# Four-layer MoE kernel: gate rows spread by broadcast loads from DRAM instead of selection products

**Profile.** The page is one execution under the profiler, slowest core; times in us unless marked ns, Lnnn a source line. Parts: engine busy times, 40 slices in busy tenths (PEclk is TensorE's granted clock), DMA queues, the critical chain, the costliest instruction groups (busy, mean ns, idle before and its releaser), DMA issues. The chain is left out here.

```text
span 1394.7 us, 18985 instructions
## 1 busy us (share of the span) xinstructions
PE 1207.5 (87%) x6034; PEld 930.7 (67%) x6034; DVE 989.3 (71%) x1885; ACT 628.1 (45%) x1136; POOL 327.1 (23%) x282
## 2 busy tenths in 40 slices
PE   0989999999999999868369899999965999999984
PEld 0666767676767676646138688888864777777763
DVE  6768696969687877452586965555545789999885
ACT  1123434353524344433174445555643565655552
POOL 3121323223131413030315243333312111111000
PEclk9989999999999999968659999999987999999997
DMA  4321222121212020100202211111024222222100
GB/s 133 121 62 61 61 76 61 46 91 46 76 59 77 24 68 24 68 16 0 87 17 106 91 61 61 42 49 61 1 66 101 69 63 65 69 74 79 35 16 31
DMA packets 55593, 84.09 MB, mean 60 GB/s; under 512 B 13005, under 2 KB 45789, under 8 KB 51189
## 3 DMA queue, kind: packets, MB, share of 16 engines
q1 hardware_dynamic: 48608, 75.12, 17.6%
q10 hardware_dynamic: 6932, 8.30, 1.8%
HBM read 74.75 MB, written 8.65 MB: 60 GB/s over the span
## 5 line engine op out<-in xcount | busy, mean ns | idle before, releaser
L1462 DVE TENSOR_TENSOR hid_lo<-hid,hid_hi 128x512 fp32r<-128x512 f32 x128 | 94.5, 743 | 96.4 <-ACT hid_hi L1373 96.2
L1315 PE MATMUL bank<-w2hi,hid_hi 128*128 128x256 f32 x512 | 130.4, 287 | 4.3 <-ACT hid_hi L1373 4.3
L1957 PE MATMUL bank<-hc_part,taps 128*128 128x512 f32 x504 | 134.1, 411 | 0.0
L1372 ACT ACTIVATE hid<-bank 128x512 f32<-128x512 f32 x128 | 76.4, 597 | 127.7 <-PE bank L1298 127.7
L1315 PE MATMUL bank<-w2lo,hid_hi 128*128 128x256 f32 x512 | 128.8, 284 | 0.0
L413 ACT ACTIVATE hid<-bank 128x512 f32<-128x512 f32 x64 | 38.1, 596 | 190.8 <-PE bank L747 185.4
L747 PE MATMUL bank<-hg_part,wproj 128*128 128x512 f32 x384 | 114.8, 434 | 8.5 <-DVE hg_part L586 4.3
L1957 PEld LDWEIGHTS bank<-hc_part,taps 128*128 128x128 f32 x504 | 94.6, 193 | 23.6 <-issue 3.2
L1315 PEld LDWEIGHTS bank<-w2hi,hid_hi 128*128 128x128 f32 x512 | 98.2, 192 | 15.4 <-ACT hid_hi L1373 7.6
L747 PE MATMUL bank<-du_part,wfc 128*128 128x512 f32 x384 | 106.1, 418 | 0.3 <-DVE mean_r L603 0.3
L747 PE MATMUL bank<-xa_part,w 128*128 128x512 f32 x384 | 100.8, 402 | 4.5 <-DVE xa_part L723 4.2
(11 more groups left out here) (262 smaller groups left out, 2673.4 us busy)
## 6 DMA issues: line engine op xcount, KB each, us to landing
w1raw<-in_L_ffn_w SPq DMA_DIRECT2D x8, 1024.0 KB, 5.5
w2raw<-in_L_ffn_w SPq DMA_DIRECT2D x8, 1024.0 KB, 4.9
w1e<-in_L_ffn_w SPq DMA_DIRECT2D x8, 1024.0 KB, 4.8
w2e<-in_L_ffn_w SPq DMA_DIRECT2D x8, 1024.0 KB, 4.8
places_b<-places SPq DMA_DIRECT2D x32, 256.0 KB, 4.7
xc<-in_xp SPq DMA_DIRECT2D x32, 129.0 KB, 2.2
xu<-in_xp SPq DMA_DIRECT2D x32, 128.0 KB, 2.2
xd<-in_xp SPq DMA_DIRECT2D x32, 128.0 KB, 2.3
```

What stands on the lines that cost most here:

```text
L1315: nc.tensor.matmul(sums_of(place, i), hid_hi[:, g % 2, i * P:(i + 1) * P], wpart[:, c, :], start=c == 0 and i % 2 == 0 and wpart is w2hi, ...
L1372: nc.scalar.activation(hid[:, g % 2, :], bank[g % 2][:], ACT.Gelu_apprx_tanh)
L1462: nc.vector.tensor_tensor(hid_lo[:, g % 2, :], hid[:, g % 2, :], hid_hi[:, g % 2, :].bitcast(F32), ALU.subtract).then_inc(lo_ready, 1)
L1957: return nc.tensor.matmul(out, lhsT, rhs, start=start, stop=stop)
```

**Old kernel.**

| what | value |
|---|---|
| time, median of 3 | 1400.22 us |
| profiled execution: time, span | 1396.55 us, 1394.7 us |
| TensorE busy | 1207.5 us (87%) |
| VectorE busy | 989.3 us (71%) |
| selection products | 64, one per expert and pair |
| the stretch 311 to 331 us (one steady body): TensorE, VectorE busy | 17.75 us, 18.27 us of 20 |
| the stretch 331 to 345 us (same body): TensorE, VectorE busy | 13.96 us, 12.79 us of 14 |
| the stretch 272 to 295 us (the expert of layer 1): TensorE, VectorE busy | 22.96 us, 17.71 us of 23 |

**Computes.**

```python
# layer 0: mixture of 8 experts, the best two of each token weigh in
router_logits = x @ w_gate.T
topk_vals, topk_idx = jax.lax.top_k(router_logits, 2)
router_weights = softmax(topk_vals)
gates = zeros((T, 8)).at[arange(T)[:, None], topk_idx].add(router_weights)
hmid = gelu(einsum('th,eih->tei', x, w_fc))
y = einsum('tei,ehi->teh', hmid, w_proj)
out = einsum('teh,te->th', y, gates)
# layer 1: a linear map per sequence, layer norm, attention matrix, one expert per pair, next_w, gelu
# layer 2: low-rank adapter, top-k tokens per expert
# layer 3: adapter, layer norm, and an 8-bit feed-forward part; its hidden values are scaled by
scale = 127.0 / clip(max(abs(h), axis=-1), 1e-5)
```

**Patch.** The gates stay in fp32. They are transposed to 8 rows, ahead of the per-sequence linear map of layer 1 on TensorE, copied to SBUF by ScalarE and stored to a DRAM scratch tensor by SyncE. SyncE then loads the row of each expert to all 128 partitions, 256 KB each, into a ring of three buffers, and `gated` multiplies by a buffer in SBUF instead of by PSUM. SyncE issues experts 0 to 2 right after the store, experts 3 and 4 after the store of x2, and experts 5 to 7 after the store of `pt`. The five VectorE steps of the bf16 split, the 64 selection products and the waits around them go. In layer 3 the pieces of the maximum have 2, 3 and 3 chunks instead of 2, 4 and 2.

```diff
+            def store_gates(n):
+                if not is_first(n):
+                    sp.wait_ge(hg_ready, PARTS * E * n)
+                sp.wait_ge(gt_ready, n + 1)
+                sp.dma_start(scratch["places"][bass.ds(n, 1), :, :, :].rearrange("o q e n -> e (o q) n"),
+                             gt[:, :].rearrange("e (q n) -> e q n", q=Q)).then_inc(gt_stored, 16)
+                sp.wait_ge(gt_stored, 16 * n + 16)
+
+            def spread_gate(n, e):
+                if e >= GR:
+                    sp.wait_ge(hg_ready, PARTS * (E * n + e - GR) + 1)
+                sp.dma_start(gb[:, e % GR, :].rearrange("p (q n) -> p q n", q=Q),
+                             scratch["places"][bass.ds(n, 1), :, e, :].to_broadcast([P, Q, S])).then_inc(gb_in[e % GR], 16)
...
+                if n is not None:
+                    store_gates(n)
+                    for e in range(GR):
+                        spread_gate(n, e)
                 if l is not None:
-                    store(l)
-                if n is not None:
+                    store_x2(l)
+                if n is not None:
+                    for e in range(GR, 5):
+                        spread_gate(n, e)
+                if l is not None:
+                    store_probs(l)
+                if n is not None:
+                    for e in range(5, E):
+                        spread_gate(n, e)
                     load_subjects(n)
                     load_expert(n)
...
             def gated(n, e):
                 dve.wait_ge(h0_ready, E * n + e + 1)
-                dve.wait_ge(gb_done, E * n + e + 1)
-                nc.vector.tensor_tensor(hid0[:, e % 2, :], hid0[:, e % 2, :], bank[2][:], ALU.mult).then_inc(hg_ready, 1)
+                dve.wait_ge(gb_in[e % GR], 16 * (len(range(e % GR, E, GR)) * n + e // GR + 1))
+                nc.vector.tensor_tensor(hid0[:, e % 2, :], hid0[:, e % 2, :], gb[:, e % GR, :], ALU.mult).then_inc(hg_ready, 1)
...
-            def gate0(n, e):
-                mm(bank[2][:], sel24[:, e, :], gt[:], True, True).then_inc(gb_done, 1)
-
             def expert0(n, e):
-                pe.wait_ge(hg_ready, PARTS * (E * n + e) + 1)
-                if e + 1 < E:
-                    gate0(n, e + 1)
...
+                if n is not None:
+                    pe.wait_ge(gp_ready, n + 1)
+                    for i in range(TILES):
+                        m = nc.tensor.transpose(bank[3][0:E, i * P:(i + 1) * P], gates[:, i, :], ident[:])
+                    m.then_inc(gt_done, 1)
                 if j is not None:
...
-                if n is not None:
-                    pe.wait_ge(gt_ready, n + 1)
-                    if l is not None:
-                        pe.wait_ge(ttt_ready, l + 1)
-                        pe.wait_ge(sd_ready, l + 1)
-                    gate0(n, 0)
                 if j is not None:
-
+                    if n is not None:
+                        pe.wait_ge(gt_ready, n + 1)
...
-            PARTS = (slice(0, 2), slice(2, 6), slice(6, HC))
+            PARTS = (slice(0, 2), slice(2, 5), slice(5, HC))
```

More of the change, by code:

```diff
@@ L95, in layers_0_and_1 @@
         ident, ones, lora_bt = keep["ident"], keep["ones"], keep["lora_bt"]
-        identb = sb("identb", [P, P], BF16)
         mean_w = sb("mean_w", [P, P])
         mean_r = sb("mean_r", [P, P], F32R)
-        sel24 = sb("sel24", [3 * E, E, P], BF16)
         iota8 = sb("iota8", [P, E])
@@ L146, in layers_0_and_1 @@
         gates = sb("gates", [P, TILES, E])
-        rest = sb("rest", [P, TILES, E])
-        gp = sb("gp", [P, TILES, 3 * E], BF16)
-        gt = sb("gt", [3 * E, N], BF16)
+        gt = sb("gt", [E, N])
+        GR = 3
+        gb = sb("gb", [P, GR, N])
         hid0 = sb("hid0", [P, 2, N])
-        sel24f = hid0[0:3 * E, :, :].rearrange("p a n -> p (a n)")
         hg_part = sb("hg_part", [P, 2, 2, N], F32R)
@@ L207, in layers_0_and_1 @@
         h0_done = sem("h0_done")
-        gb_done = sem("gb_done")
+        gt_stored = sem("gt_stored")
+        gb_in = [sem(f"gb_in{i}") for i in range(3)]
         h0_ready = sem("h0_ready")
@@ L249, in layers_0_and_1 @@
         block = ctx.enter_context(nc.Block())
-        consts = [(ident, t["ident"]), (ones, t["ones"]), (keep["iota64"], t["iota64"]), (sel24f, t["sel24"]),
+        consts = [(ident, t["ident"]), (ones, t["ones"]), (keep["iota64"], t["iota64"]),
                   (iota8, t["iota8"]), (wgate, t["L0_ffn_w_gate"]), (attn_raw, t["L1_ffn_attn_w"].rearrange("p k n -> p (k n)")), (next_raw, t["L1_ffn_next_w"].rearrange("p k n -> p (k n)")),
@@ L313, in load_expert, with store_x2, store_probs @@
                     sp.dma_start(raw[:], t[name][bass.ds(j, 1), :, :].rearrange("o p n -> p (o n)")).then_inc(done, 16)
-            def store(l):
+            def store_gates(n):
[10 more added lines that the diff above has]
+                             scratch["places"][bass.ds(n, 1), :, e, :].to_broadcast([P, Q, S])).then_inc(gb_in[e % GR], 16)
+            def store_x2(l):
                 sp.wait_ge(x2t_ready, 2 * l + 2)
                 sp.dma_start(scratch["x2"][bass.ds(l, 1), :, :].rearrange("o p n -> p (o n)"), x2tok[:]).then_inc(x2_stored, 16)
+            def store_probs(l):
                 sp.wait_ge(pt_ready, l + 1)
@@ L425, in body @@
                         nc.scalar.activation(og[:, o, :], bank[6 + o][:], ACT.Gelu, bias=next_b[:, o:o + 1]).then_inc(og_ready, 1)
+                if n is not None:
+                    act.wait_ge(gt_done, n + 1)
+                    nc.scalar.copy(gt[:], bank[3][0:E, :]).then_inc(gt_ready, 1)
                 if j is not None:
@@ L435, in body @@
                                                  bias=bc[:, q, o:o + 1]).then_inc(y_ready, 1)
-                if n is not None:
-                    act.wait_ge(gt_done, n + 1)
-                    nc.scalar.copy(gt[:], bank[3][0:3 * E, 0:N // 2].bitcast(BF16)).then_inc(gt_ready, 1)
                 if l is not None:
@@ L529, in gating @@
             def gating(n):
-                STEPS = 21
+                STEPS = 16
                 done = [0]
@@ L567, in gating @@
                 settle()
[L568 to L576, removed]
                 assert done[0] == STEPS
-                settle()
-                nc.vector.tensor_copy(gp[:, :, 2 * E:3 * E], rest[:]).then_inc(gp_ready, 1)
+                nc.vector.tensor_tensor(gates[:], pick[:, 0, :, :], pick[:, 1, :, :], ALU.add).then_inc(gp_ready, 1)
             def gated(n, e):
                 dve.wait_ge(h0_ready, E * n + e + 1)
-                dve.wait_ge(gb_done, E * n + e + 1)
-                nc.vector.tensor_tensor(hid0[:, e % 2, :], hid0[:, e % 2, :], bank[2][:], ALU.mult).then_inc(hg_ready, 1)
+                dve.wait_ge(gb_in[e % GR], 16 * (len(range(e % GR, E, GR)) * n + e // GR + 1))
+                nc.vector.tensor_tensor(hid0[:, e % 2, :], hid0[:, e % 2, :], gb[:, e % GR, :], ALU.mult).then_inc(hg_ready, 1)
                 dve.wait_ge(hg_ready, PARTS * (E * n + e) + 1)
@@ L592, in setup @@
                 dve.wait_ge(consts_in, 16 * len(consts))
-                nc.vector.tensor_copy(identb[:], ident[:]).then_inc(setup_v, 1)
-                nc.vector.tensor_copy(all_of(sel24), sel24f[:]).then_inc(setup_v, 1)
                 nc.vector.tensor_copy(lang_f[:], lang_i[:]).then_inc(setup_v, 1)
-                dve.wait_ge(setup_v, 3)
+                dve.wait_ge(setup_v, 1)
                 nc.vector.tensor_scalar(lmask[:], lang_f[:], lrow[:, 0:1], None, ALU.is_equal).then_inc(setup_v, 1)
@@ L807, in body @@
                     if is_first(n):
-                        pe.wait_ge(setup_v, 6)
+                        pe.wait_ge(setup_v, 4)
                         pe.wait_ge(setup_p, 1)
@@ L2136, in prepare @@
     t["iota8"] = np.tile(np.arange(E, dtype=np.float32), (P, 1))
-    t["sel24"] = np.tile(np.kron(np.eye(E, dtype=np.float32), np.ones((1, P), np.float32)), (3, 1))
     t["embrow"] = np.array([[p - LR if LR <= p < LR + LANGS else p - EMB_LO if p >= EMB_LO else -1] for p in range(RE)], np.float32)
```

**After the run.** New time over old: 1.0208, so slower.

The changed kernel takes 1429.16 us (median of 4 runs, 1425.88 to 1430.4) against 1400.05 us, a ratio of 1.0208 (95% interval 1.0178 to 1.0237): it is slower by 29 us. The profiled execution has a span of 1427.7 us, 33.0 us more than before; the profiled execution of the old kernel took 1396.55 us, 3.5 us under that kernel's median, so the difference between these two traces is some 4 us larger than that between the medians.

A forecast was written before the change was run, and what follows sets the result against it. VectorE was taken to set the end of layer 0's expert stretch, with its standstill before expert 5 added. Terms +28 (steady bodies), +9 (first two) and -3 (layer 3) gave +34 us: 1434 us, range 1410 to 1452.

The forecast's parts named there:

- The wait in the steady bodies: Layer 0, before expert 5's product: VectorE stands still some 5.3 us for the load; net 4.7 us per body, 28 us.
- The return of 0.6 us: Six steady bodies: without the wait for bank 2, perhaps 0.6 us per body is won back.
- TensorE's products off the path: Layer 0 experts: 64 selection products leave TensorE, 20 us; little reaches the end, as VectorE was the limit.
- The first two bodies: Store and load, estimated 7 us, stand open before expert 0; less products saved, 9 us together.
- Layer 3: Maximum's reductions: two 3-chunk pieces take 3.8 to 5.8 us instead of 5.12; -0.4 us for each of 8 pairs, -3 us.
- The strongest way to the other side: Loads land in time or standstill falls into slack; TensorE keeps 20 us, layer 3 gives 5: 1375 us; chance of faster 0.14.

**Why the prediction was right, and which of its terms were off.**

**Main cause.** The change put the load of expert 5's gate row behind the store of the layer 2 probabilities in SyncE's list, and that store waits for a VectorE copy that stands directly in front of expert 5's product. VectorE stands still there in six of the eight layer 0 bodies, 5.11 to 6.33 us each and 34.2 us in sum. With only those loads moved ahead of the store, the kernel took 1393.46 us instead of 1429.16 us. One such load with its wait, added to the old kernel, raised it from 1400.89 to 1427.76 us.

**Direction and total: right.** The prediction was 1434 us in a range of 1410 to 1452; measured were 1429.16 us. The sum of +34 us came from +28 (six steady bodies), +9 (first two bodies) and -3 (layer 3). The +29 us measured has other parts: about +34, +6 and -10.6. That the total came within 5 us is partly luck, as the first term was too small and the other two erred the other way.

**The wait in the steady bodies: the mechanism right, the term too small.** It was put at 5.3 us per body, less 0.6 us that the dropped wait for a PSUM bank was to give back. Measured per body is 5.7 us of waiting, and from the first copy of the probabilities to the last the delay grew from 5.8 to 40.0 us: +34.2 us where +28 was summed. One body, from one set of gates to the next, shows where it lies. It is the fifth; in the old kernel its copy of `pt` starts at 334.22 and expert 5's product at 334.82. First the gates before, then three lines after:

```profile
301.03 0.19 DVE L568 TENSOR_TENSOR gates<-pick 128x32 f32<-128x32 f32 x1
```

```profile
319.48 0.19 DVE L594 TENSOR_TENSOR gates<-pick 128x32 f32<-128x32 f32 x1
...
353.52 0.68 DVE L716 COPY pt<-bank 8x512 f32<-8x512 f32 x1
359.99 0.69 DVE L599 TENSOR_TENSOR hid<-hid,gb 128x512 f32<-128x512 f32 x1 [5.79 <-DMA gb<-places]
```

The next gates start at 375.00 before and at 399.63 after. All in us:

| section of the body | before | after | difference |
|---|---|---|---|
| gates ready to copy of `pt` | 33.19 | 34.04 | +0.85 |
| copy of `pt` to expert 5's product | 0.60 | 6.47 | +5.87 |
| expert 5's product to the next gates | 40.18 | 39.64 | -0.54 |
| sum | 73.97 | 80.15 | +6.18 |

The return of 0.6 us was wrong: expert 0's product came only 0.15 us earlier behind the gates, and a later product lost 0.73 us to GpSimd (last section). The wait for the bank, 0.62 us, did go. But the gate transposes now stand ahead of the linear map on TensorE, which starts 1.78 us behind the gates instead of 1.33, and VectorE's step in front of expert 0's product comes 0.44 us later (10.14 instead of 9.70 us behind the gates). With the loads moved ahead of the store, the delay went from 6.3 us at the first copy of `pt` to 5.4 us at the last: the six bodies gain only 0.9 us together.

**TensorE's products off the path: right, with a rest open.** 64 selection products at 0.31 us each are 20 us less work for TensorE. That they would not reach the end, because VectorE sets the pace in this stretch, fits the kernel with the moved loads: without the standstill the six bodies gain 0.9 us in all. Five of these bodies lose 0.73 us each to GpSimd, so by an estimate from these numbers some 4 to 5 us might show without that loss; no run separates the two.

**The first two bodies: too much.** They were put at +9 us, with an estimated 7 us of store and load in front of expert 0. From the issue of the store to expert 0's product it took 6.3 us in both (46.84 to 53.10, 88.97 to 95.28). VectorE waited 9.78 and 9.03 us there, but in the old kernel it had waited 3.15 and 6.56 us at the same places for the selection product. At the third pair's gates the kernel was 4.9 us late (158.56 against 153.65), at the first copy of `pt` 5.8 us. Of these, 2.1 us were there before the first gates were made (43.14 against 41.00 us). That is hardly scatter: the three profiled kernels with gate loads make them at 43.1 to 43.7 us, the three with selection products at 40.8 to 41.1. Its cause was not sought.

**Layer 3: the term that was mis-sized most.** A reduction over 3 chunks was put between 1.9 and 2.9 us, and -0.4 us per pair of sequences was taken, near the middle (5.12 less 4.8 is 0.3), -3 us in all. It took 1.92 us, at the rate of the small piece: the pair fell from 3.86 + 1.26 to 1.92 + 1.93 us, 1.06 to 1.27 us less in each of 8 bodies, 9.7 us in sum. The old kernel with the new pieces alone took 1390.17 us, 10.7 us less than its 1400.89; the changed kernel with the old pieces took 1439.72 us, 10.6 us more. So this half of the change is a gain, and the other half alone costs 39 us (1439.72 against 1400.89).

**The strongest way to the other side** was that the loads land in time or the standstill falls into slack. It did not happen, but the kernel with the moved loads is the first case of it: 1393.46 us, and even there TensorE's 20 us do not show in the total. It is 7.4 us under the old kernel, less than the 10.7 us of the pieces alone; the two intervals overlap, so the difference of 3.3 us is not certain.

By the Trainium skill, "DMA: Bandwidth & Descriptors", section on the anatomy of one DMA (written for DMAs issued from GpSimd), a semaphore wait happens on the issuing sequencer before dispatch, and DMA engines only work off their queues. The trace agrees for loads issued from SyncE: in one body all three were issued from 274.86 us on, behind the store at 274.25, though their gates had been in DRAM since before expert 0 and their buffers were free by 269.14.

**What to carry to other kernels.**

An in-order issue list makes a dependency between transfers that have none: before a load is put behind a store, look at which instruction releases that store and where it stands relative to the load's user; here they were 0.6 us apart and a load takes 4.9 us. Work taken off an engine is worth what the last wait of that stretch says, here VectorE's, not the work's own length: 20 us off TensorE came with 0.9 us in six bodies. And time each half of a combined change apart: 10.7 us of gain were hidden behind 39 us of loss.

**What the runs showed of the hardware that was not expected.**

The reduction of 128x512 outputs on VectorE did not grow evenly with the number of chunks: 1.26 us for 2, 1.92 us for 3 and 3.86 us for 4 chunks, at the same stride. Per element these are 1.23, 1.25 and 1.88 ns. Why 4 is slow was not tried.

A product whose operands both lie in SBUF was stretched while GpSimd worked, and the one that reads PSUM was not. First the changed kernel, then the old one with one load and VectorE's wait for it added, where the product still reads PSUM; same place in the body, expert 3:

```profile
342.66 2.34 POOL L395 TENSOR_TENSOR tsum<-xc 128x1024 f32<-128x1024 f32 x1
...
343.18 2.38 DVE L599 TENSOR_TENSOR hid<-hid,gb 128x512 f32<-128x512 f32 x1
...
345.59 0.43 DVE L601 CAST hg_part<-hid 128x512 fp32r<-128x512 f32 x1
```

```profile
334.58 2.34 POOL L376 TENSOR_TENSOR tsum<-xc 128x1024 f32<-128x1024 f32 x1
...
335.10 0.68 DVE L590 TENSOR_TENSOR hid<-hid,bank 128x512 f32<-128x512 f32 x1
335.81 1.40 DVE L592 CAST hg_part<-hid 128x512 fp32r<-128x512 f32 x1
```

The product takes 2.38 us instead of 0.68, and the cast behind it 0.43 instead of 1.40, as GpSimd is done by then: 0.73 us net, in six of the eight bodies. The product ends 0.56 us behind the end of GpSimd's operation (345.56 and 345.00). The Trainium skill, "GPSIMD Engine Reference", section on specifications, says that GpSimd shares its SBUF interfaces with VectorE and contends with instructions that have two SBUF inputs or run in a two-port mode. The traces agree for the product: with two SBUF inputs it is stretched, with one input in PSUM it is not. The cast has one SBUF input; whether it runs in a two-port mode no trace shows.

Behind TensorE's 3.92 us of idle time the six products of expert 5 took 2.79 us, and the mean granted clock from 281 to 286 us was 0.66, between the levels of 1.2 and 2.4 GHz (1.00 from 276 to 281 and from 286 to 291); in the kernel with the moved loads the same six took 1.55 us.
